# Decoder layer on one core: the query and key halves of a projection in two slots, ternary weights by ScalarE, another order of the last feed-forward chunks

**Profiler page.** How to read it: one execution, slowest core, us unless ns; L and a number is a source line. 1 busy time by engine, 2 the same in 40 slices (tenths; PEclk the granted TensorE clock), 3 DMA queues, 4 the chain that set the end, 5 groups by cost and what they waited for, 6 DMA issues and landing times. The chain is left out here.

```text
span 1117.5 us, 20747 instructions
## 1 busy us (share of the span) xinstructions
PE 951.5 (85%) x7237; PEld 657.5 (59%) x7237; DVE 822.0 (74%) x1470; ACT 594.6 (53%) x1677; POOL 447.5 (40%) x808
## 2 busy tenths in 40 slices
PE   0284889898989898976747799999999999999985
PEld 0263666767777676753424466666666666666653
DVE  7654998888888889897678977757566665657443
ACT  0333888888887878796635565232223332332221
POOL 0000223232322223232337754756657484756321
PEclk9987999999999999998679899999999999999988
DMA  9247543444343544346028864555355443554000
GB/s 365 74 110 219 149 116 102 141 105 144 98 132 92 139 111 127 112 130 163 21 65 238 212 182 111 123 142 123 104 123 128 123 124 92 122 122 119 10 20 20
DMA packets 83064, 138.38 MB, mean 124 GB/s; under 512 B 9776, under 2 KB 58992, under 8 KB 77584
## 3 DMA queue, kind: packets, MB, share of 16 engines
q1 hardware_dynamic: 82960, 137.06, 44.9%
HBM read 103.38 MB, written 16.86 MB: 108 GB/s over the span
## 5 line engine op out<-in xcount | busy, mean ns | idle before, releaser
L649 ACT ACTIVATE probs<-ps_s,neg_bias 128x256 f32<-128x256 f32 x512 | 236.1, 474 | 86.1 <-DVE neg_bias L821 85.5
L1112 PE MATMUL ps_c<-w_qkv,prod_hi 128*128 128x512 f16 (+3 forms) x1024 | 218.6, 303 | 22.2 <-DVE gated L1320 15.7
L1255 POOL TENSOR_TENSOR prod_lo<-prod,prod_hi 128x1024 f16<-128x1024 f32 x64 | 143.3, 2246 | 148.6 <-ACT prod_hi L1195 119.1
L813 DVE TENSOR_REDUCE row_max<-ps_s 128x4 f32<-128x1024 f32 x128 | 156.2, 1220 | 48.6 <-PE ps_s L463 47.9
L474 PE MATMUL ps_p<-x_halves,w_qkv 128*128 128x256 f16 x1344 | 160.1, 277 | 21.4 <-DVE qk L827 21.4
L1155 PE MATMUL ps_h<-y_hi,w_qkv 128*128 128x256 f16 x704 | 161.3, 276 | 1.4 <-DVE y_lo L1352 1.4
L1155 PE MATMUL ps_h<-y_lo,w_qkv 128*128 128x256 f16 x704 | 161.2, 275 | 0.0
L474 PEld LDWEIGHTS ps_p<-x_halves,w_qkv 128*128 128x128 f16 x1344 | 132.6, 99 | 41.7 <-DVE qk L827 24.2
L1112 PEld LDWEIGHTS ps_c<-w_qkv,prod_hi 128*128 128x128 f16 x1024 | 99.8, 99 | 87.5 <-issue 23.5
L1112 PE MATMUL ps_c<-w_qkv,prod_lo 128*128 128x512 f16 (+3 forms) x512 | 149.1, 304 | 0.0
L1363 DVE SCALAR_TENSOR_TENSOR g<-h,ffn_scal,ps_h 128x256 f32<-128x256 f32 x88 | 42.0, 477 | 132.0 <-ACT h L1222 132.0
(11 more groups left out here) (192 smaller groups left out, 1721.9 us busy)
## 6 DMA issues: line engine op xcount, KB each, us to landing
stack<-qk SPq DMA_DIRECT2D x384, 64.0 KB, 2.1
x_halves<-in_ctx_gate SPq DMA_DIRECT2D x16, 1024.0 KB, 9.3
xT<-in_ctx_gate SPq DMA_DIRECT2D x16, 1024.0 KB, 7.0
w_chunk<-in_wffn SPq DMA_DIRECT2D x8, 1056.0 KB, 6.2
w_chunk<-in_wffn SPq DMA_DIRECT2D x33, 256.0 KB, 5.2
toeplitz<-filt_halves_dram SPq DMA_DIRECT2D x8, 1024.0 KB
w_qkv<-toeplitz SPq DMA_DIRECT2D x32, 256.0 KB, 3.5
x_stage<-in_xT SPq DMA_DIRECT2D x4, 1024.0 KB, 9.0
```

The lines of the kernel that those rows point to most:

```text
L649: ins = act.activation(probs[:, slot % 4, w, s, :], ps_s[:, 2 * (slot % 2) + w, s, :], ACT.Exp, bias=neg_bias[:, slot % 2, w, s:s + 1], sc ...
L813: dve.tensor_reduce(row_max[:, hp], ps_s[:, 2 * hp:2 * hp + 2], AX, ALU.max).then_inc(max_done, 1)
L1112: ins = pe.matmul(ps_c[:, n % 2, mb * P:D], x[:, h % 2, cols].rearrange("p g i j -> p (g i j)"), toep[:, h % TOEP_SLOTS, half, 0:D - mb * ...
L1255: pool.tensor_tensor(prod_lo[:, h % 2, at], prod[:, h % 2, at], prod_hi[:, h % 2, at], ALU.subtract).then_inc(lo_ready, 1)
```

**Old kernel.**

- median of 3 runs: 1119.28 us (1118.06 to 1120.47)
- profiled execution, its own time: 1119.32 us
- its span: 1117.5 us
- PE, DVE, ACT, POOL busy: 951.5, 822.0, 594.6, 447.5 us
- 200 to 300 us (attention): PE 92.47, DVE 88.15, ACT 83.45 us of 100
- 576 to 656 us (opening of the convolution): PE busy 13.90, 11.43, 11.18, 12.61, 15.02 us in slices of 16; DMA share 0.41, 0.97, 0.74, 0.87, 0.78
- 700 to 1050 us: PE busy throughout, granted clock 1.00
- 1050 to 1080 us: PE 26.00 us of 30, granted clock 0.89

**Reference program.**

```python
x = layernorm(x + attention(x))          # x: 8 x 256 x 512, f32
x = layernorm(x + xattn(x, k, fside, ctx, ctx))
x = layernorm(x + ffn(x))

# attention: 16 heads of 32, two softmaxes
attn1 = softmax(q1 @ k1.T / sqrt(32)); attn2 = softmax(q2 @ k2.T / sqrt(32))
out = ((attn1 - lam * attn2) @ v) @ o_w.T

# xattn: for each of 32 filters, kv[i,j] = v[i] * x2[j], causal convolution along 512 by k, plus kv * skip,
# gated by x1 and summed over i
# ffn: w1, w3: 1365 x 512, w2: 512 x 1365
def ternary_quant(w):
    s = mean(abs(w)); return clip(round(w / s), -1, 1) * s
g = silu(x @ w1q.T) * (x @ w3q.T); y = g @ w2q.T
```

**Patch.**

- In steps that attend, a pair's q half (12 matmuls) stands at the end of the even slot, behind the transposes, and its k half in the odd slot behind the scores. ScalarE's copy moves to the odd slot, VectorE's subtraction to the next even slot. The first step is as before.
- Ternary weights: ScalarE adds 1.5 x 2^23 to w / s in f32, which rounds it, then takes the sign of what is left. VectorE has no part in it. Weights come in loads of three pieces (768 KB) from an array in that order, with three such loads ahead; before, one piece (256 KB) each, with four ahead.
- The Toeplitz matrices lie in memory with both halves of a row together.
- Tile 6 has its first six chunks further apart, and five chunks, not three, behind the last convolution unit; its third norm comes two units later.
- In the last tile, the third norm's root for one half is taken by VectorE, beside GpSimd's for the other.

```diff
+            def project_half(n, at, p, i):
+                blk, w_at = p // 2, p % 2 * 2
+                if i == 0:
+                    wait(pe, qk_lo, n * PAIRS + p)
+                for c in range(KC):
+                    for k, (w, x) in enumerate(((w_hi, x_hi), (w_hi, x_lo), (w_lo, x_hi))):
+                        ins = pe.matmul(ps_p[:, i, :], w4(w, w_at + i)[:, c, blk * P:blk * P + P], x[:, at, c * S:c * S + S],
+                                        start=(c == 0 and k == 0), stop=(c == KC - 1 and k == 2))
+                if i == 1:
+                    ins.then_inc(qk_done, 1)
...
-                    if now["project"] and slot % 2 == 0:
+                    if now == PREPARE and slot % 2 == 0:
...
+                    if now["project"] and now["attend"] and slot % 2 == 1:
+                        project_half(n, 1 - par, slot // 2, 1)
...
+                    if now["project"] and now["attend"] and slot % 2 == 0:
+                        project_half(n, 1 - par, slot // 2, 0)
...
-                    if now["project"] and slot % 2 == 0:
+                    if now["project"] and slot % 2 == (1 if now["attend"] else 0):
...
+            def pair_low(n, p, src):
+                blk, w = p // 2, p % 2
+                dve.wait_ge(qk_hi, n * PAIRS + p + 1)
+                dve.tensor_tensor(qk[:, blk % 2, 1:4:2, w, :], src, qk[:, blk % 2, 0:4:2, w, :], ALU.subtract).then_inc(qk_lo, 1)
...
+                    if now["project"] and now["attend"] and slot % 2 == 0 and slot > 0:
+                        pair_low(n, slot // 2 - 1, ps_p[:])
+                    if now["close"] and slot == 0:
+                        pair_low(b, PAIRS - 1, ps_p[:])
...
-            return (k + 1) * TILE_UNITS + HID_AT + (c * HID_SLOTS // HC if k < TILES - 1 else c)
+            first = (k + 1) * TILE_UNITS + HID_AT
+            if k < TILES - 2:
+                return first + c * HID_SLOTS // HC
+            if k == TILES - 1:
+                return first + c
+            return first + (c * 3 // 2 if c < HC - LATE else TILE_UNITS - HID_AT + c - HC + LATE)
...
-            def load_piece(p):
-                wait(sp, ternary_done, p - PIECE_SLOTS + 1)
-                c, k = p // 3, p % 3
-                sp.dma_start(piece(p), d["wffn"][:, k, c * D:(c + 1) * D]).then_inc(piece_loaded[p % PIECE_SLOTS], 16)
+            def load_pieces(c):
+                wait(sp, ternary_done, 3 * (c - PIECE_SLOTS) + 3)
+                sp.dma_start(pieces(c), d["wpieces"][c]).then_inc(piece_loaded[c % PIECE_SLOTS], 16)
...
+            for c in range(1, PIECE_SLOTS):
+                load_pieces(c)
...
-                if PIECE_SLOTS <= n + PIECE_SLOTS - 1 < PIECES:
-                    load_piece(n + PIECE_SLOTS - 1)
+                if n % 3 == 1 and PIECE_SLOTS <= n // 3 + PIECE_SLOTS < HC:
+                    load_pieces(n // 3 + PIECE_SLOTS)
...
-            def below_limit(p):
-                k = p % 3
-                act.wait_ge(piece_loaded[p % PIECE_SLOTS], 16 * (p // PIECE_SLOTS + 1))
-                wait(act, below_done, p)
-                act.activation(sign[:], piece(p), ACT.Sign, bias=limit[:, 1, k:k + 1], scale=-1.0).then_inc(sign_done, 1)
-                act.wait_ge(sign_done, p + 1)
-                wait(act, ternary_done, p - 1)
-                act.activation(below[:, p % 2, :], sign[:], ACT.Relu).then_inc(below_done, 1)
+            def round_of(p):
+                c, k = p // 3, p % 3
+                act.wait_ge(piece_loaded[c % PIECE_SLOTS], 16 * (c // PIECE_SLOTS + 1))
+                wait(act, ternary_done, p - 1)
+                act.activation(rounded[:, p % 2, :], pieces(c)[:, k * D:(k + 1) * D], ACT.Identity,
+                               bias=t["round_at"][:, 0:1], scale=inv_mean[:, k:k + 1]).then_inc(rounded_done, 1)
+            def ternary_of(p):
+                act.wait_ge(rounded_done, p + 1)
+                act.activation(ternary[:, p // 3, p % 3, :], rounded[:, p % 2, :], ACT.Sign, bias=t["round_at"][:, 1:2]).then_inc(ternary_done, 1)
...
-            def ternary_of(p):
-                c, k = p // 3, p % 3
-                dve.wait_ge(below_done, p + 1)
-                dve.scalar_tensor_tensor(out=ternary[:, c, k, :], in0=piece(p), scalar=limit[:, 0, k:k + 1],
-                                         in1=below[:, p % 2, :], op0=ALU.is_gt, op1=ALU.subtract).then_inc(ternary_done, 1)
...
+            def last_tile(k):
...
+                dve.wait_ge(moments3_done, 2 * k + 2)
+                root_column(Chain(dve, last_chain), dve, rstd[:, 1, 1:2], moments[:, 1, 1, 1:2], [x[:, 1, 1:2] for x in nt])
...
-    d["toeplitz"] = nc.dram_tensor("toeplitz", (FILTERS, 2, P, D), F16, kind="Internal").ap()
+    d["toeplitz"] = nc.dram_tensor("toeplitz", (FILTERS, P, 2, D), F16, kind="Internal").ap()
```

More of the change, by code:

```diff
@@ L44 @@
 G_SCALE = 2.0 ** -24
+ROUND_AT = 1.5 * 2.0 ** 23
 CX, CQ1, CK1, CQ2, CK2, CV, CO, CK, CLAM = range(9)
@@ L252 @@
 PIECES = 3 * HC
-PIECE_SLOTS = 4
+PIECE_SLOTS = 3
 CHUNK = WCOLS // B
@@ L334, in attention @@
         ctx_chain, ctx_scale_ready, ones_ready = sem("ctx_chain"), sem("ctx_scale_ready"), sem("ones_ready")
-        wsum_ready, wall_done, limit_chain, limit_ready = sem("wsum_ready"), sem("wall_done"), sem("limit_chain"), sem("limit_ready")
+        wsum_ready, wall_done, limit_chain = sem("wsum_ready"), sem("wall_done"), sem("limit_chain")
         drain_chain, spread_done = sem("drain_chain"), sem("spread_done")
@@ L338, in attention @@
         block = ctx.enter_context(nc.Block())
-        def pair_sum(slot, now):
-            return ps_p if now["attend"] else ps_s[:, slot // 2 % 4]
         def steps(eng, step, drain):
@@ L366, in toeplitz @@
                               ap=[[D + P, TOEP_FILTERS], [-1, P], [1, D]])
-                dst = d["toeplitz"][at:at + TOEP_FILTERS, half]
+                dst = d["toeplitz"][at:at + TOEP_FILTERS, :, half]
                 sp.dma_start(dst, src).then_inc(t["toep_written"], 16)
@@ L379, in first_loads @@
                 for h in range(TOEP_SLOTS):
-                    sp.dma_start(t["toep"][:, h], d["toeplitz"][h].rearrange("a p n -> p a n")).then_inc(t["toep_loaded"][h], 16)
+                    sp.dma_start(t["toep"][:, h], d["toeplitz"][h]).then_inc(t["toep_loaded"][h], 16)
                 sp.wait_ge(stacked, B * NBLK * COPIES * 16)
@@ L387, in first_loads @@
                 sp.wait_ge(chunk_summed, B * 3)
-                for p in range(PIECE_SLOTS):
-                    sp.dma_start(t["piece"](p), d["wffn"][:, p % 3, p // 3 * D:p // 3 * D + D]).then_inc(t["piece_loaded"][p], 16)
+                sp.dma_start(t["first_pieces"], d["wpieces"][0]).then_inc(t["piece_loaded"][0], 16)
             def step(b, par, now, before):
@@ L465, in step @@
                         ins.then_inc(scores_done, 1)
-                    if now["project"] and slot % 2 == 0:
+                    if now == PREPARE and slot % 2 == 0:
                         blk, w_at = slot // 4, slot % 4
-                        wait(pe, qk_lo, n * PAIRS + slot // 2 if now["attend"] else slot // 2 - 3)
+                        wait(pe, qk_lo, slot // 2 - 3)
                         for i in range(2):
@@ L473, in step @@
                                 for k, (w, x) in enumerate(((w_hi, x_hi), (w_hi, x_lo), (w_lo, x_hi))):
-                                    ins = pe.matmul(pair_sum(slot, now)[:, i, :], w4(w, w_at + i)[:, c, blk * P:blk * P + P],
+                                    ins = pe.matmul(ps_s[:, slot // 2 % 4, i, :], w4(w, w_at + i)[:, c, blk * P:blk * P + P],
                                                     x[:, 1 - par, c * S:c * S + S], start=(c == 0 and k == 0), stop=(c == KC - 1 and k == 2))
                         ins.then_inc(qk_done, 1)
+                    if now["project"] and now["attend"] and slot % 2 == 1:
+                        project_half(n, 1 - par, slot // 2, 1)
                     if now["project"] and slot == V_FIRST:
@@ L662, in step @@
                             wait(act, stacked, (n * NBLK + blk - 1) * COPIES * 16)
-                        act.copy(qk[:, blk % 2, 0:4:2, w, :], pair_sum(slot, now)[:]).then_inc(qk_hi, 1)
+                        act.copy(qk[:, blk % 2, 0:4:2, w, :], ps_p[:] if now["attend"] else ps_s[:, slot // 2 % 4]).then_inc(qk_hi, 1)
                     if (at := lagging(b, par, slot, PV_LAG, now)) is not None and at[1] % PER_BLK == PER_BLK - 1:
@@ L785, in weight_limits @@
             def weight_limits():
-                mean, limit, scal = t["w_mean"], t["limit"], t["ffn_scal"]
+                mean, scal = t["w_mean"], t["ffn_scal"]
                 dve.wait_ge(wall_done, 1)
@@ L789, in weight_limits @@
                 ch.then(dve.tensor_scalar(mean[:], ps_p[:, 0, 0:3], float(np.float32(1.0 / (HID * D))), None, ALU.mult))
-                ch.then(dve.tensor_scalar(limit[:, 0, :], mean[:], 0.5, None, ALU.mult))
-                ch.then(dve.tensor_scalar(limit[:, 1, :], mean[:], -0.5, None, ALU.mult))
```

(86 more changed lines are left out.)

**After the run.** Change in run time: +5.5%.

The changed kernel took 1180.28 us (1179.28 to 1181.21), the kernel before 1118.67 us in the same comparison: 1.0548 times as long, 95% interval 1.053 to 1.0566. The prediction said 1084 us.

What follows compares the result with a forecast made beforehand. It saw TensorE over 90% busy in the attention, and the convolution's opening, mostly behind gates on VectorE, as the larger term. Savings of 10 + 16 + 9 = 35 us gave 1084 us, between 1066 and 1103; faster 0.94.

Steps and rivals of the forecast that it cites:

- The step that failed: Attention: twelve projection matmuls in each slot shorten the longest gap between scores, winning a quarter of the 37.7 us wait, 10 us.
- the danger: Attention: each pair's second half waits for ScalarE's and VectorE's part of the pair before on one sum buffer, missing 0.4 us.
- worst time of 1123 us: Strongest slower case: 0.4 us missed in each of 56 pairs, opening bound by the same bytes, SyncE held longer by loads.
- The opening: Start of the convolution: ternary work leaves VectorE, and half of its 32.0 us is won, 16 us.
- The end: Last tiles and last output: chunks moved into the norm's gap and roots side by side save 9 us together.
- the chunks: End: two chunks of tile 6 moved into the gap of the last tile's norm save about 6 us.
- the roots: Last output: two root chains of about 3 us each, side by side on two engines, save 3 us.

**Why the prediction was wrong.**

**The cause.** The change made the kernel 61.6 us slower (1118.67 to 1180.28 us) because of the new places of the q and k halves in the attention. With the old attention order and all else as changed the kernel took 1103.14 us, and its convolution began at 575.7 us, as before the change (575.8), and not at 649.6 as after. No matmul was added, and the clock is not the reason: between 125 and 560 us the granted clock was 0.97 before and 0.98 after. What changed is a loop from one pair of projections to the next through three engines that each work in program order, around one sum buffer. Before, TensorE made the pair right behind the even slot's scores, ScalarE copied it in that slot, VectorE subtracted it in the odd slot, and the next pair was wanted a slot later. Between 125 and 560 us VectorE waited 1.0 us in all for the copy (us in total, times, longest), and TensorE 6.6 us for the subtraction:

```profile
DVE qk L827 <- ACT qk L663: 1.0, 6, 0.2
```

After, the k half ends the pair only in the odd slot, and the copy stands there behind the odd slot's exponentials and behind the mixedT copy, which waits for transposes at the end of the slot. The subtraction falls into the next even slot, and the q half of the next pair is wanted in that same slot, ahead of the next scores. The timeline after shows it: transposes at 251.11, mixedT copy (of those transposes) at 251.75, the pair's copy at 252.23, the even slot's maximum from 252.19 to 253.42, subtraction at 253.53, q half at 254.27 after 1.16 us of waiting, scores at 255.59. Between 125 and 520 us TensorE waited 48.2 us for the subtraction, against 6.6 before, and the maxima 106.9 us for scores, against 37.7.

**How much of it is shown, and what is open.** Moving the subtraction ahead of the even slot's maximum alone changed nothing (1180.48 us); moving the pair's copy ahead of the mixedT copy as well gave 1146.05 us. So 34 us of the loss go with the pair's copy standing behind the mixedT copy, as measured with the subtraction ahead of the maximum. With both moves, VectorE still waited 65.1 us for the pair's copy, which follows the odd slot's exponentials. Putting the q half of that kernel in front of the transposes only turned 56.4 us of waits at the transposes into 51.3 us ahead of the q half (1144.44 us). The last 40 us (616.0 against 575.7 us at the first convolution matmul) went away only with the old order as a whole; that they are the lost slot between copy, subtraction and reuse is read from the waits and was not isolated. Moving the pair's copy alone was not tried. The crowding of the odd slots, which also hold value, output and mixing products, does not look like the main cause: with all 24 projection matmuls in them the kernel took 1155.87 us, 24 us less than with twelve. By the timeline it plays a part through the late transposes that the mixedT copy waits for; no run took that apart.

The Trainium skill says in "TensorE: Matmul & The Clock Gate", under "Step-by-step: what each phase is for", that only weight loads are pulled ahead and "The MATMULs themselves stay in program order". The trace agrees: the next head's scores, at 255.59 us, stayed behind the q half that had waited 1.16 us.

**The step that failed.** The prediction took the 37.7 us that the maxima waited for scores as the price of 24 matmuls between two heads' scores, and gave a quarter back for twelve and twelve: 10 us won, where 73.8 us were lost. It counted matmuls per slot, taking the wait for their number alone, and did not follow the pair's subtraction to its new place in VectorE's order nor the copy in ScalarE's. The maxima's wait for scores rose by 69.2 us instead. The prediction did name the danger, a wait of each pair for the one before on one buffer, but with 0.4 us for each of 56 pairs; 73.8 / 56 is 1.3 us, more than three times that, and its worst time of 1123 us was still 57 us short.

**The opening was right in direction and mis-sized.** The prediction took half of VectorE's 32.0 us of ternary work in the convolution's opening as won, 16 us. The opening, from the first convolution matmul to the first feed-forward matmul, fell from 71.3 to 66.8 us after, and to 64.9 us with the attention as before: 4.5 to 6.4 us. VectorE was relieved (busy 42.30 us of 67 after, 63.34 of 72 before), and TensorE's waits ahead of its convolution matmuls fell from 22.2 to 13.9 us, 8.3 us, in the 80 us from the start of each opening. The bytes of the stretch stayed (201 GB/s over 72 us before and 216 GB/s over 67 us after are 14.5 MB each), and the chain ran through loads of gate rows of 13.68 and 11.42 us. SyncE's late issue of them, behind its wait for ternary pieces, does not explain the missing gain: with the old attention order and the piece loads issued three units later the gate rows were issued 3.0 to 11.6 us sooner, and the opening took 64.2 us and not 64.9. The DMA share rose from 0.77 to 0.91. That the bytes set the rest is argued from these numbers and not shown: no run moved fewer, VectorE itself waited only 5.0 us for gate rows after, and TensorE was busy for 55.80 us of the 67. What bounds the opening stays open.

**The end was right for the chunks and half right for the roots.** Moving two chunks of tile 6, the last tile but one, into the gap of the last tile's norm was to save 6 us; the stretch from the first to the last feed-forward matmul fell by 6.9 us, and by 6.1 us with the attention as before. From the last convolution matmul to the last feed-forward one it took 44.5 us with five chunks of tile 6, where it had taken 47.2 us with three. No run moved the chunks alone. And where the last tile's first two chunks had taken 6.60 us behind a pause, with a granted clock of 0.89 over 1050 to 1080 us, no chunk there took more than 1.85 us after, at a granted clock of 1.00 from 1122 to 1142 us. Taking the roots of the two halves side by side on VectorE and GpSimd was to save 3 us, and the span behind the last feed-forward matmul fell by 1.3 us (16.2 to 14.9). The roots themselves gave 2.5 us: the last output began 11.3 us behind that matmul before and 8.8 us after. But the two stores, issued 3.1 us apart before, were now issued 0.6 us apart, and from the start of the last output to the end of the span it took 6.1 us, where it had taken 4.9. The term left out was that store.

**The sum of these parts.** Opening, chunks and roots were to save 25 us; with the attention as before they and the rest of the change saved 13 us (1103.14 against 1116.13 us for the kernel before).

**What to carry to other kernels.**

When work is spread more evenly over slots, follow each value round its loop before counting matmuls: where in every engine's program order its producer, its copy and its release stand, and how many slots lie between release and reuse. Here, halving a block that shares one buffer took the subtraction and the reuse of the buffer into the same slot, and the wait stood ahead of the next scores: between 200 and 300 us the busy times of TensorE, VectorE and ScalarE all fell, from 92.47, 88.15 and 83.45 us to 80.88, 73.10 and 72.62 us. A wait that is moved and only changes its name (56.4 us at the transposes, 51.3 us ahead of the q half, at 1146.05 and 1144.44 us) suggests that the loop, and not the place, is what bounds.

**What the runs showed of the hardware that was not expected.**

Loads issued earlier into fuller DMA engines did not all land sooner. With the old attention order the third and the fifth load of gate rows, 1 MB each, took 9.2 us each, and the DMA share from 575 to 640 us was 0.77 (216 GB/s). With the piece loads later and these two issued 8.5 and 11.6 us sooner, they took 17.92 and 22.31 us, with a share of 0.91 (223 GB/s) in that stretch, and landed 0.2 and 1.6 us later than without the move.

VectorE's product of 128x1024 f32 took 1415 ns on average before (576 to 656 us) and 1892 ns after (649 to 729 us), though VectorE was less busy in the opening: 63.34 us of 72 before, 42.30 us of 67 after. With the old attention order and the rest as changed it took 1683 ns. GpSimd's subtraction of the low halves went the other way, from 2493 to 2199 ns. No run looked for the reason.
